# Multiplying the chunk sums by a stacked unit matrix in place of transposing them

### What does this kernel compute?

```python
def L0(x):                       # sweeps 0 and 1
    e = scaled_dense(x) + x      # diag * x @ W_u / W_i, first 2048 rows / the others
    h = adj @ (adj.T @ e)
    return layernorm(h) * gamma + beta + x
def L1(x):                       # sweeps 2, 3, 4
    w = adj * adj
    for W, b in ((W0, b0), (W1, b1), (W2, b2)):
        x = (w @ x) @ W.T + b
    return x
def L2(x):                       # sweep 5
    Ax = adj @ x
    return 1.0 - 0.1 * x - 0.01 * sum(x * Ax, axis=1, keepdims=True)
def L3(x):                       # sweep 6
    neigh = (adj @ x) / (sum(adj, axis=1, keepdims=True) + 1.0)
    return concat([x, neigh], -1) @ W.T
for L in (L0, L1, L2, L3):
    x = layernorm(x + L(x))
```

### What was edited?

In sweeps 0, 1 and 5 the chunk sum is multiplied by a unit matrix that stands twice, as an eighth matrix of `weights_sb`, by the same eight 64-row pieces per chunk that the other sweeps use for their weights. Four transposes by `eye_sb` are thus replaced, and `nat` holds the finished sum of the halves. VectorE's reductions that added the halves are gone: in sweep 0 a copy stands in their place, in sweeps 1 and 5 the next operation reads `nat` directly. Each of the two loads of the weights has 128 KB where it had 112.

```diff
-PROJECT = {2: W_L1_0, 3: W_L1_1, 4: W_L1_2, 6: W_NEIGH}
+PROJECT = {0: W_UNIT, 1: W_UNIT, 5: W_UNIT, 2: W_L1_0, 3: W_L1_1, 4: W_L1_2, 6: W_NEIGH}
...
-        w_sb = sb("weights_sb", [P, 7, D])
+        w_sb = sb("weights_sb", [P, 8, D])
...
                     for q in range(TC):
                         rows_q = acc_sb[m % 2][:, q * P:(q + 1) * P]
-                        if ms in PROJECT:
-
-                            for half in (slice(0, D), slice(D, P)):
-                                last = nc.tensor.matmul(nat[m % 2][half, 0, q, :], rows_q[:, half], w_sb[:, PROJECT[ms], :],
-                                                        start=True, stop=True)
-                        else:
-                            last = nc.tensor.transpose(nat_halves[m % 2][:, q, :], rows_q, eye_sb[:])
+
+                        for half in (slice(0, D), slice(D, P)):
+                            last = nc.tensor.matmul(nat[m % 2][half, 0, q, :], rows_q[:, half], w_sb[:, PROJECT[ms], :],
+                                                    start=True, stop=True)
...
-                if s not in PROJECT:
-
-                    both = nat_halves[n % 2].rearrange("p t (h d) -> p t d h", h=2)
                 if s == 0:
-                    last = V.tensor_reduce(dst, both, AX.X, ALU.add)
+                    last = V.tensor_copy(dst, src)
                 elif s == 1:
-                    link(V.tensor_reduce(h0[:], both, AX.X, ALU.add))
-                    centre(h0[:])
+                    centre(src)
...
                 elif s == 5:
                     x2 = feat[RESIDUAL[s]][:, rows, :]
-                    link(V.tensor_reduce(h0[:], both, AX.X, ALU.add))
-                    link(V.tensor_tensor(h0[:], h0[:], x2, ALU.mult))
+                    link(V.tensor_tensor(h0[:], src, x2, ALU.mult))
                     link(V.tensor_reduce(s4[:], h0[:], AX.X, ALU.add))
...
-        L3[:, :D].T, L3[:, D:].T], axis=1))
+        L3[:, :D].T, L3[:, D:].T, np.eye(D, dtype=np.float32)], axis=1))
```

More of the change, by code:

```diff
@@ L39 @@
 EARLY = {0: range(0, NC), 1: range(5, NC)}
-W_USER, W_ITEM, W_L1_0, W_L1_1, W_L1_2, W_SELF, W_NEIGH = range(7)
-PROJECT = {2: W_L1_0, 3: W_L1_1, 4: W_L1_2, 6: W_NEIGH}
+W_USER, W_ITEM, W_L1_0, W_L1_1, W_L1_2, W_SELF, W_NEIGH, W_UNIT = range(8)
+PROJECT = {0: W_UNIT, 1: W_UNIT, 5: W_UNIT, 2: W_L1_0, 3: W_L1_1, 4: W_L1_2, 6: W_NEIGH}
 V_GAMMA, V_BETA, V_B0, V_B1, V_B2 = range(5)
@@ L287, in layers_kernel @@
         nat = [ps(f"nat{q}", [P, 2, TC, D]) for q in range(2)]
-        nat_halves = [b[:].rearrange("p a t d -> p (a t d)").rearrange("p (t e) -> p t e", t=TC) for b in nat]
         tr = [ps(f"transposed{q}", [P, C]) for q in range(2)]
```

### What did one profiled run look like?

The page is one execution under the profiler, slowest core; times in us unless marked ns, Lnnn a source line. Parts: engine busy times, 40 slices in busy tenths (PEclk is TensorE's granted clock), DMA queues, the critical chain, the costliest instruction groups (busy, mean ns, idle before and its releaser), DMA issues.

```text
span 1362.9 us, 14532 instructions
## 1 busy us (share of the span) xinstructions
PE 1325.4 (97%) x6128; PEld 518.2 (38%) x6128; DVE 500.1 (37%) x736; ACT 440.5 (32%) x341; POOL 50.6 (4%) x55
## 2 busy tenths in 40 slices
PE   7999999999999989999999999999999999999997
PEld 6333334333333323444334443333333344433333
DVE  4999877753233222110011100322112533223434
ACT  2110212111433575655466554455662000000000
POOL 0000000010000000000000000000000000000101
PEclk7999999999999999999999999999999899999999
DMA  9999999999999856878578877588869587869993
GB/s 382 422 421 420 421 421 421 421 421 421 421 421 388 296 182 226 298 263 284 193 283 294 286 253 257 199 282 280 295 223 352 179 277 267 283 220 400 419 421 122
DMA packets 65408, 433.97 MB, mean 318 GB/s; under 512 B 12224, under 2 KB 12608, under 8 KB 12736
## 3 DMA queue, kind: packets, MB, share of 16 engines
q1 hardware_dynamic: 60064, 431.73, 83.1%
q10 hardware_dynamic: 5280, 1.31, 0.4%
HBM read 431.71 MB, written 1.31 MB: 318 GB/s over the span
## 4 chain that ended last, share of the span: by engine, by line
PE 89%; DMA 6%; DVE 3%; issue 1%; POOL 1%; SPq 0%; POOLq 0%; DVEq 0%
PE acc L489 41%; PE acc_next L478 25%; PE acc_next L489 16%; DMA slot<-in_A_transposed 4%; DMA slot<-in_A_natural 2%; PE transposed L463 2%; PE nat L514 1%; PE nat L517 1%; POOL row_rstd L412 1%; PE nat L432 0%; PE nat L524 0%; PE transposed L499 0%; PE acc_next L424 0%; PE acc L432 0%; DMA par_sb<-in_par 0%
## 5 line engine op out<-in xcount | busy, mean ns | idle before, releaser
L489 PE MATMUL acc<-slot,features 128*64 128x512 f32 x2784 | 641.5, 600 | 12.9 <-DVE features L553 7.0
L396 ACT ACTIVATE slot<-slot 128x2048 f32<-128x2048 f32 x210 | 395.9, 1906 | 384.8 <-DMA slot<-in_A_transposed 169.2
L478 PE MATMUL acc_next<-slot,features 128*128 128x512 f32 x792 | 345.1, 594 | 0.0
L489 PEld LDWEIGHTS acc<-slot,features 128*64 128x64 f32 x2784 | 192.8, 138 | 389.2 <-issue 360.4
L489 PE MATMUL acc_next<-slot,features 128*64 128x512 f32 x1112 | 260.5, 593 | 0.0
L478 PEld LDWEIGHTS acc_next<-slot,features 128*128 128x128 f32 x792 | 148.8, 190 | 187.2 <-issue 182.6
L626 DVE TENSOR_REDUCE rowsums_then_x3T<-slot 128x4 f32<-128x2048 f32 x85 | 190.1, 2281 | 15.7 <-DMA slot<-in_A_natural 14.9
L637 DVE TENSOR_TENSOR acc_sb<-acc,partial 128x512 f32<-128x512 f32 x47 | 32.5, 692 | 439.1 <-issue 201.2
L489 PEld LDWEIGHTS acc_next<-slot,features 128*64 128x64 f32 x1112 | 78.3, 137 | 154.5 <-issue 152.2
L384 ACT ACTIVATE partial<-transposed 128x512 f32<-128x512 f32 x60 | 35.2, 593 | 205.3 <-PE transposed L463 205.3
L639 DVE COPY acc_sb<-acc 128x512 f32<-128x512 f32 x23 | 15.9, 692 | 228.8 <-PE acc L489 186.0
(11 more groups left out here) (62 smaller groups left out, 296.1 us busy)
## 6 DMA issues: line engine op xcount, KB each, us to landing
slot<-in_A_transposed SPq DMA_DIRECT2D x325, 1024.0 KB, 6.8
slot<-in_A_natural SPq DMA_DIRECT2D x85, 1024.0 KB, 26.5
out<-features ACTq DMA_DIRECT2D x10, 128.0 KB, 13.8
slot<-in_x SPq DMA_DIRECT2D x1, 1024.0 KB, 4.8
slot<-in_x SPq DMA_DIRECT2D x1, 256.0 KB, 5.2
weights_sb<-in_weights SPq DMA_DIRECT2D x2, 112.0 KB, 4.8
vectors_sb<-in_vecs SPq DMA_DIRECT2D x1, 160.0 KB, 4.3
eye_sb<-in_eye SPq DMA_DIRECT2D x1, 64.0 KB, 4.9
```

What stands on the lines that cost most here:

```text
L396: nc.scalar.activation(slot_sb[bufs[dst]["slot"]][:], source[:], ACT.Square).then_inc(squares_done, 1)
L478: last = nc.tensor.matmul(bank[:], feats[:, st["J"] * TC + q, low:low + 2, :].rearrange("p b d -> p (b d)"), a[:, q, :], start=NEXT in fir ...
L489: last = nc.tensor.matmul(bank[half, :], x_op[:, st["J"] * TC + q, :], a[:, q, :], start=part in first and q < 2, stop=ends_here and q >= 2)
```

### How long did it take before?

| | |
|---|---|
| time, median of 3 | 1366.13 us (1364.59 to 1366.29) |
| profiled execution: its time, its span | 1364.98 us, 1362.9 us |
| TensorE matmuls busy | 1325.4 us (97%) |
| VectorE busy | 500.1 us (37%) |
| ScalarE busy | 440.5 us (32%) |
| HBM read | 431.71 MB, mean 318 GB/s |
| chain that ended last | PE 89%, DMA 6%, DVE 3%, issue 1%, POOL 1% |
| transposes of the chunk sums (line 517) | 120 matmuls, 20.2 us busy |
| projections (line 514) | 640 matmul records, 26.3 us busy |
| additions of the halves (lines 567, 569, 586) | 3 x 10 reductions, 6.8, 6.9 and 6.8 us busy |
| clock granted to TensorE, mean | 0.988 of full speed |

### What was expected?

Bounds: input stream in the first third, then TensorE, except two joints waiting on VectorE. Gains 1.6, 1.3 and 1.4 us, less 0.3 and 0.1, stated as 3.9 to 4.3 off 1366.1, gave 1362.0 us (1359.8 to 1365.2, 8 in 10).

### Did it help?

Change in run time: -0.39%.

| | before | after |
|---|---|---|
| time, median of 6 runs each | 1366.59 us (1364.59 to 1367.14) | 1360.73 us (1360.05 to 1362.03) |
| ratio, 95% interval | | 0.9961 (0.9949 to 0.9973) |
| profiled execution: its time, its span | 1364.98, 1362.9 us | 1361.39, 1359.3 us |
| TensorE matmuls busy | 1325.4 us, 6128 | 1322.0 us, 6488 |
| VectorE busy | 500.1 us | 483.9 us |

What follows compares the result with a forecast made beforehand.

Steps and rivals of the forecast that it cites:

- Sweep 0 and the start of sweep 1 gain nothing, the stream takes it: Sweep 0 and first chunks of sweep 1: gain 0, because the full DMA input stream sets the time until 344 us.
- 0.27 us for each later chunk of sweep 1, about six: Later sweep 1 chunks: TensorE saves 0.12 + 0.15 us each where 64-wide accumulation follows, 6 x 0.27 = 1.6 us.
- Sweep 5 gives 1.0 us net, the settled chunks lose 0.07 each: Sweep 5: about five chunks with 64-wide work behind them gain 1.3 us; the others lose 0.07 each, 0.3 in all.
- Two joints, 0.7 us each: After sweep 1's last and sweep 5's first chunk: TensorE idles for VectorE, whose 0.69 us reduction goes; 1.4 us together.
- Only the two joints put the reduction on the path: VectorE in sweeps 1 and 5: losing the 0.69 us reduction shortens the path only at the two joints.
- The larger weights delay the start by 0.1 us: Kernel start: weights 32 KB larger make it 0.1 us later.
- The strongest way to slower: Behind stalls at lower clock, eight weight loads cost 0.5 us more than four; about 1371 us; chance of slower 0.04.

### Why was the prediction right?

The forecast was 1362.0 us, 3.9 to 4.3 us off; the kernel took 1360.73 against 1366.59 us, ratio 0.9961 (0.9949 to 0.9973), 5.3 us off with an interval of 3.7 to 7.0. The cause of the gain: in sweeps 1 and 5 TensorE spends 0.27 us less on each chunk that stands between 64-wide accumulations (0.47 + 1.72 us where 0.59 + 1.87 stood, for the product or transposes of the chunk sum and the eight records behind them), and at two places TensorE waits for VectorE to finish a chunk (the two joints: behind the last chunk of sweep 1, and behind the first of sweep 5), where a 0.70 us reduction is gone from the path. The change at those two places alone took 1364.7 us, ratio 0.9990, 1.4 us off (0 to 2.6); at all others alone 1362.85 us, ratio 0.9977, 3.1 us off (1.1 to 5.2). The chains show both parts. How they share the gain is known only within these intervals, of which the first reaches down to nothing.

- **"Sweep 0 and the start of sweep 1 gain nothing, the stream takes it" (the input stream, the limit until 344 us): right.** With the change in sweep 0 alone the kernel took 1366.93 us against 1366.5, ratio 1.0005 (0.9995 to 1.0014), and the chain in sweep 1 came 0.40 us later. With the whole change TensorE waited 3.7 us for loads between 280 and 350 us, where it had waited 2.2: what it saved went into these waits. DMA stands at 420 to 422 GB/s from 330 to 360 us in all these kernels. It is a limit with little to spare, though: with 128-row products, at 1.03 us a chunk, the chain in that stretch followed TensorE and no longer a load, and sweep 1's step behind it came at 352.12 us instead of 351.23.
- **"0.27 us for each later chunk of sweep 1, about six": the price right, the count one too high.** The chain shows five times 0.27, 1.35 us; the sixth chunk is the joint's own.
- **"Sweep 5 gives 1.0 us net, the settled chunks lose 0.07 each": right in all, one chunk priced too high.** From the features of sweep 5's first chunk to sweep 6 the chain is 2.12 us shorter; 1.17 of this is a granted clock that came back sooner behind the second joint, which leaves 0.95 us. And in the settled chunks (those with a 128-wide run behind them) the 40 records take 17.36 us instead of 17.17 behind a step 0.12 shorter. What the 64-wide step saves at its own border to 64-wide work, it pays at the next border to 128-wide work. The chunk right behind the joint gives only 0.14: there, behind a wait, the step took 0.69 us as sixteen records and 0.67 as four at full clock, and 1.12 either way at a clock of 0.50, so that its 0.12 us are not saved.
- **"Two joints, 0.7 us each": a little too small.** They gave 0.84 and 0.85 us, since TensorE's 0.11 us is on the path there too. The forecast had TensorE idle through the whole joint. At the first it still worked for 3.6 us on other records and waited 5.8 (5.2 after the change), but the step and VectorE's chain stand one behind the other, so each piece of them counts.
- **"Only the two joints put the reduction on the path": true of the two traces compared, and not of every execution.** With the change in sweep 0 alone, and with the joints alone changed, the clock behind the second joint came back sooner, and the reduction of the next chunk stood on the chain a third time. An estimate from these rows: in an execution with that clock the change is worth 0.72 us at this place (the 0.70 us reduction and its 0.02 of issue) instead of 0.14.
- **"The larger weights delay the start by 0.1 us": too small.** TensorE's first transpose came at 8.61 instead of 8.21 us in the trace of the change, and 0.27 to 0.70 us later in the four others with the larger weights. The chain behind the stream's last wait came 0.25 us later.
- **The strongest way to slower, that eight 64-row products cost 0.5 us more than four transposes at a lower clock: not seen.** With the unit product in all chunks but those of the joints, the first step behind the second joint took 1.12 us as sixteen records at a clock of 0.50, and in the kernel before it took 1.12 us as four. (Its 0.5 us in 20 chunks would be 10 us on the forecast, 1372 and not 1371.)

The terms of the forecast's sum make 3.9 us; no term stands for the step from there to 4.3. Summed from the chain, with the clock's part taken out, the change gives +0.25 (behind the stream) - 1.35 (sweep 1) - 1.69 (the two joints) - 0.95 (the rest of sweep 5) = -3.74 us. Between this and the measured 5.3 us there are some 1.6 us that no piece of the chain explains, and why the time fell by more than the forecast's 3.9 to 4.3 us is shown by no run. The profiled executions differ by only 3.6 us in their own times (1364.98 and 1361.39): that of the kernel before lies 1.6 us below its median, that of the change 0.7 above. What scatters by that much is TensorE's granted clock behind a joint. From the first step behind the wait at the start of sweep 4, where these kernels have the same code, to the next one, the kernel before took 7.56 us (879.26 to 886.82), and the changed kernel the same; the kernel changed at the two joints took 9.25 (880.22 to 889.47), and the three other variants 9.23 to 9.25. Whether the change makes the lower clock rarer is left open. The means point that way: two of its six executions had a mean granted clock of 0.990, and none of 25 of the kernel before was above 0.988.

These windows are the stretch at the start of sweep 4, of the kernel before and then of the kernel changed at the joints alone (clock, DMA share and GB/s at the end):

```profile
880.00:884.00 4.00, 4.00 (x20) 1.29 (x18) 2.71 (x7) 0.00 (x0) 0.94 (x1) 1.00 0.87 295
884.00:888.00 4.00, 4.00 (x36) 1.64 (x34) 2.28 (x5) 0.00 (x0) 0.07 (x1) 1.00 0.93 322
```

```profile
880.00:884.00 4.00, 3.78 (x26) 1.58 (x28) 2.88 (x8) 0.00 (x0) 0.00 (x0) 0.65 0.82 334
884.00:888.00 4.00, 4.00 (x18) 1.20 (x16) 1.31 (x3) 0.00 (x0) 1.01 (x1) 0.92 0.69 260
```

### What carries over to other kernels?

Price a small TensorE step together with the work on both sides of it: where its width differs from its neighbours', each border cost 0.15 to 0.19 us here, more than the step's own difference of 0.12. Instruction counts mislead: sixteen records in 64-row pieces took 0.47 us, eight in full rows 1.03, four transposes 0.59. And take the terms of a sum stage by stage: the same edit was worth nothing under the full input stream, 0.27 us a chunk where TensorE is the limit and its neighbours are 64 wide, and 0.84 at a joint where one engine waits for the other.

### What did the runs show that was not expected?

- Full-row float32 products by a 64-column moving operand took 1.03 us for four, 0.26 each, more than the eight 64-row products that do the same work (0.47 us for all). They made the kernel 7.6 us slower than transposes, though VectorE was spared the same reductions.
- After its wait for VectorE at the end of sweep 1 (5.1 to 5.8 us without work), TensorE starts at a granted clock of 0.50 in all these traces, but for how long varies: the same sixteen records took 5.12 us before, 6.32 after, 6.34 with the joints alone changed, 5.69 with all but the joints changed, 6.23 with sweep 0 alone changed and 5.66 with full rows; at full clock sixteen take 3.44. A gain of 0.84 us at a joint can be lost or doubled in one execution.
- A faster engine can uncover another engine's work. With the clock at 1.00 behind the second joint TensorE had to wait for VectorE once more, and 7.52 us from step to step was the floor that VectorE set; with the clock at 0.50 for most of the stretch TensorE was the slower one, with 8.84.
